# Routing the first feed-forward batch inside the last state-space batch, and router scores in four column tiles

**Trace summary.** One profiled execution on the slowest core, in us unless ns is written; L12 is line 12 of the kernel. 1 busy time (PEld: TensorE's weight loads), 2 busy tenths in 40 slices (PEclk: granted clock), 3 DMA queues, 4 the chain that ended last, 5 costly groups with the idle time before them and its releaser, 6 DMA issues. The chain is left out here.

```text
span 4408.8 us, 180329 instructions
## 1 busy us (share of the span) xinstructions
PE 4032.3 (91%) x76786; PEld 2474.8 (56%) x76786; DVE 3213.8 (73%) x5520; ACT 2316.9 (53%) x5803; POOL 887.4 (20%) x1800
## 2 busy tenths in 40 slices
PE   7999999999999999999999999757878769999999
PEld 4666666666666666666666666523333324444443
DVE  4888888888888888888888888469999971212211
ACT  4667676676766667666676666434344331111110
POOL 1323333332333323233232333000000000000000
PEclk8999999999999999999999999778989889999999
DMA  2212222122221212212122221142323323000000
GB/s 74 69 59 64 69 62 69 54 74 60 66 66 57 76 53 72 69 55 76 55 69 64 66 62 54 40 136 79 89 86 92 82 79 132 10 19 29 0 19 10
DMA packets 133581, 277.34 MB, mean 63 GB/s; under 512 B 20860, under 2 KB 62352, under 8 KB 129328
## 3 DMA queue, kind: packets, MB, share of 16 engines
q1 hardware_dynamic: 132640, 265.61, 19.6%
q10 hardware_dynamic: 144, 0.20, 0.0%
HBM read 235.09 MB, written 30.67 MB: 60 GB/s over the span
## 5 line engine op out<-in xcount | busy, mean ns | idle before, releaser
L421 PE MATMUL a_pb<-a_x_t,a_w_qkv 128*128 128x512 f32 x1536 | 839.5, 638 | 17.0 <-DMA a_x_t<-in_x_t 9.0
L1318 DVE TENSOR_TENSOR a_nq<-a_nq,a_tot 128x512 f32<-128x512 f32 (+1 forms) x768 | 491.2, 681 | 121.7 <-PE a_pb L452 81.4
L1280 DVE SCALAR_TENSOR_TENSOR a_acc<-a_pb,a_taps,a_acc 128x511 f32<-128x511 f32 (+2 forms) x576 | 425.5, 739 | 43.9 <-ACT a_acc L864 14.9
L2010 PE MATMUL m_p_y<-m_h,m_ident 128*128 128x512 f32 x512 | 281.2, 701 | 121.5 <-DVE m_h L2208 121.5
L452 PEld LDWEIGHTS a_pb<-a_nq,a_ks 128*32 128x32 f32 x20480 | 212.7, 111 | 208.1 <-issue 144.5
L2476 PE MATMUL f_pb<-f_x_t,f_w_gu 128*128 128x512 f32 x704 | 308.0, 592 | 0.0
L421 PEld LDWEIGHTS a_pb<-a_x_t,a_w_qkv 128*128 128x128 f32 x1536 | 240.2, 191 | 100.3 <-issue 67.9
L452 PE MATMUL a_pb<-a_nq,a_ks 128*32 128x32 f32 x20480 | 250.5, 200 | 49.6 <-DVE a_nq L1309 35.1
L2530 ACT ACTIVATE f_gate<-f_pb 128x512 f32<-128x512 f32 x132 | 78.8, 597 | 410.6 <-PE f_pb L2476 274.3
L2202 DVE TENSOR_TENSOR_SCAN m_h<-m_da,m_h 128x2048 f32<-128x2048 f32 x64 | 283.2, 4424 | 6.9 <-ACT m_da L2131 1.5
L1682 POOL COPY a_apt<-a_apt_fine 32x256 f32<-32x256 f32 x256 | 100.5, 393 | 910.1 <-DVE a_apt_fine L1336 884.6
(11 more groups left out here) (295 smaller groups left out, 8784.0 us busy)
## 6 DMA issues: line engine op xcount, KB each, us to landing
a_rows<-rows SPq DMA_DIRECT2D x192, 512.0 KB, 3.9
a_amp_sums<-amp_sums SPq DMA_DIRECT2D x64, 508.0 KB, 3.7
attn_o<-a_o_t SPq DMA_DIRECT2D x64, 256.0 KB, 2.6
m_b_rows<-ssm_bc SPq DMA_DIRECT2D x64, 256.0 KB, 3.7
m_c_rows<-ssm_bc SPq DMA_DIRECT2D x64, 256.0 KB, 4.5
m_o_t<-attn_o SPq DMA_DIRECT2D x16, 1024.0 KB, 8.6
a_w_qkv<-in_w_qkv SPq DMA_DIRECT2D x48, 256.0 KB, 2.8
f_w_gu<-in_w_gu SPq DMA_DIRECT2D x3, 1536.0 KB, 19.3
```

Of the source, the lines that this page charges most:

```text
L421: mm = nc.tensor.matmul(pb[:, V_BANK if i == P_V else KQ_BANK], w_qkv[:, i, k], x_t[:, k, b * T:(b + 1) * T], start=(k == 0), stop=(k == D ...
L1280: last = nc.vector.scalar_tensor_tensor(acc[:, i, d:T], src[:, 0:T - d], taps[:, i, 3 - d:4 - d], acc[:, i, d:T], ALU.mult, ALU.add)
L1318: last = nc.vector.tensor_tensor(part, part, spread(blocks, list(part.shape)), ALU.mult)
L2010: nc.tensor.matmul(p_y[:, et], ident[:], h[:, (b * DS + n) % 3, et], start=(n == 0), stop=(n == DS - 1), skip_group_check=True).then_inc(s ...
```

**Old kernel.**

| what | value |
|---|---|
| time, median of 3 | 4391.4 us (4386.33 to 4396.34) |
| profiled execution | 4410.57 us, span 4408.8 us |
| TensorE busy, whole span | 4032.3 us (91%) |
| VectorE busy, whole span | 3213.8 us (73%) |
| 2885 to 3050 us (state space, batch 0) | TensorE 120.23, VectorE 138.42 of 165 us, clock 0.85 |
| 3400 to 3575 us (state space, batch 3) | TensorE 135.25, VectorE 170.49 of 175 us, clock 0.91 |
| 3575 to 3635 us (end of state space) | TensorE 27.67, VectorE 36.41 of 60 us, clock 0.68 |
| 3635 to 3663 us (start of feed-forward) | TensorE 17.79, VectorE 5.23 of 28 us, clock 0.65, DMA 353 GB/s |
| 3700 to 3800 us (items of batch 0) | TensorE 100 of 100 us, clock 0.99 |
| VectorE's routing instructions | 0.2 to 0.4 us each, the two masks and two shares 0.42 us each |
| TensorE's matmuls in column tiles (attention, 128*32 by 128x32) | 20,480 of 200 ns each, 250.5 us busy in all |

**Task.**

```python
x = _layernorm(x + attention(x))                 # 16 heads, delta rule at two rates
x = _layernorm(x + state_space(ctx_1024, x))     # below: ssm
x = _layernorm(x + feed_forward(x))              # below: ffn
...
# ssm, per step: DI = 512 channels, DS = 16 states, gated by silu(z), z = x
dA = jnp.exp(d_t[..., None] * A)
state = state * dA + (d_t * u_t)[..., None] * B_t[:, None, :]
y_t = jnp.einsum('ben,bn->be', state, C_t)
...
# ffn: B, S, D = 4, 512, 512; DFF = 1408; E, K, R = 8, 2, 16; all float32
gate_base = xf @ Wg.T
up_base = xf @ Wu.T
base_out = jax.nn.silu(gate_base) * up_base @ Wd.T
probs = jax.nn.softmax((xf @ Wr.T).astype(jnp.float32), axis=-1)
topw, topi = jax.lax.top_k(probs, K)
expert_w = jnp.sum(jax.nn.one_hot(topi, E, dtype=x.dtype) * topw[..., None], axis=1)
# for each expert e, weighted by expert_w and summed onto base_out:
g_lora = xf @ Ag_e.T @ Bg_e.T * SCALING
u_lora = xf @ Au_e.T @ Bu_e.T * SCALING
h = jax.nn.silu(gate_base + g_lora) * (up_base + u_lora)
d_delta = h @ Ad_e.T @ Bd_e.T * SCALING
```

**Patch.** The routing of batch 0 moves from the feed-forward stage into the state-space stage's batch 3. There x2_t of batch 0 and a_gu are loaded in row 5 into the space of w_in and ctx_t; TensorE issues the scores at step 50 and the two halves of the rank projection at steps 54 and 60; VectorE does the routing instructions at step 58 and, in four pieces that are the instructions of `route`, before the four `add_gated` of the end; TensorE transposes the masks after the last `turn_gated`; ScalarE copies the ranks and shares. w_gu is loaded after the last attention projection into the space of w_o and o_t, which both stages now share. ident, w_r and before are loaded once, in the state-space stage, where TensorE's first wait now also covers w_r and before; they stand behind both ctx_t loads in the queue. The feed-forward stage begins with the items of batch 0; their tiles x2_t, chosen, share and h_base lie in space that both stages share.

For batches 1 to 3 the scores are computed the other way round: w_r, padded to 32 columns, is the weight and x2_t moves with 512 columns. The four chunks of the sum go to four column tiles of TensorE, so that one bank holds four partial sums in 32 partitions each. ScalarE copies them, and four small matmuls with a matrix `fold` add them and turn them after the first output product.

```diff
+        ctx_t = io["soon"][:, 0:4 * T].rearrange("p (q k t) -> p q k t", q=2, k=2)
+        w_in = io["soon"][:, 4 * T:].rearrange("p (k d) -> p k d", k=2)
+        x2_t_0 = io["soon"][:, 0:4 * T].rearrange("p (k t) -> p k t", k=DC)
+        a_gu = io["soon"][:, 4 * T:].rearrange("p (s k r) -> p s k r", s=2, k=DC)
...
+        chosen = du[:, 0].rearrange("p (s k) t -> p s k t", s=2)
+        wide = du[:, 1].rearrange("p q (t r) -> p q t r", t=TT)
+        share = io["shared"][:, 2, 0:2 * T].rearrange("p (s t) -> p s t", s=2)
+        rank_rows = io["shared"][:, 2, 2 * T:4 * T].rearrange("p (s t) -> p s t", s=2)
...
+        w_gu = io["big"][:, 0:2 * DC * DFF].rearrange("p (s k c) -> p s k c", s=2, k=DC)
...
+        SCORE, RANK_U, SHIFT_S, RANK_G = 50, 54, 58, 60
...
                 sp.dma_start(ctx_t[:, 0], io["ctx_t"][2]).then_inc(ctx_in[0], 16)
+                sp.dma_start(w_r[:], io["w_r"]).then_inc(weights, 16)
+                sp.dma_start(before[:], io["before"]).then_inc(weights, 16)
...
+                        if n == 5 and b == B - 1:
+                            sp.wait_ge(projected, (B - 1) * ET)
+                            sp.wait_ge(x2_t_stored, 16)
+                            sp.dma_start(x2_t_0, io["x2_t"][0]).then_inc(soon_in, 16)
+                            sp.dma_start(a_gu, io["a_gu"]).then_inc(soon_in, 16)
...
+                sp.wait_ge(o_sum, B * TT)
+                for at in range(0, FC * P, 3 * P):
+                    cols_of = slice(at, min(at + 3 * P, FC * P))
+                    loaded = io["base_weights"] if at == 0 else io["more_weights"]
+                    sp.dma_start(w_gu[:, :, :, cols_of], io["w_gu"][:, :, :, cols_of]).then_inc(loaded, 16)
...
-                pe.wait_ge(weights, 64)
+                pe.wait_ge(weights, 16 * 6)
...
+                def score():
+
+                    pe.wait_ge(soon_in, 32)
+                    pe.wait_ge(soft_kept, (B - 1) * ET)
+                    for tt in range(TT):
+                        for k in range(DC):
+                            mm = nc.tensor.matmul(p_x[:, 0, tt * E:(tt + 1) * E], x2_t_0[:, k, tt * P:(tt + 1) * P],
+                                                  w_r[:, k, 0:E], start=(k == 0), stop=(k == DC - 1))
+                    mm.then_inc(scores, 1)
+
+                def rank(side):
+
+                    if side == 0:
+                        pe.wait_ge(shifted, 1)
+                    for k in range(DC):
+                        mm = nc.tensor.matmul(p_x[:, side], a_gu[:, side, k], x2_t_0[:, k],
+                                              start=(k == 0), stop=(k == DC - 1))
+                    mm.then_inc(rank_sum, 1)
+
+                def turn_masks():
+
+                    pe.wait_ge(wide_ready, 1)
+                    pe.wait_ge(y_ready, B * ET)
+                    for q in range(4):
+                        for tt in range(TT):
+                            mm = nc.tensor.transpose(p_y[:, q, tt * P:(tt + 1) * P], wide[:, q, tt], ident[:])
+                    mm.then_inc(turned, 1)
...
+                        if b == B - 1 and i == SCORE:
+                            score()
+                        if b == B - 1 and i == RANK_U:
+                            rank(1)
+                        if b == B - 1 and i == RANK_G:
+                            rank(0)
                 for j in range(B * N - ET, B * N):
                     sum_state(j)
                 for lt in range(TT):
                     turn_gated(B - 1, lt)
+                turn_masks()
...
+                def keep_rank(side):
+
+                    act.wait_ge(rank_sum, 2 - side)
+                    nc.scalar.copy(rank_rows[:, side], p_x[:, side]).then_inc(rank_ready, 1)
+
+                def exp_shifted():
+
+                    act.wait_ge(shifted, 1)
+                    nc.scalar.activation(probs[:, 1], probs[:, 0], ACT.Exp).then_inc(exped, 1)
+
+                def keep_share(slot):
+
+                    act.wait_ge(turned, 1)
+                    nc.scalar.copy(share[:, slot], p_y[:, 2 + slot]).then_inc(share_ready, 1)
...
+                keep_rank(1)
+                exp_shifted()
+                keep_rank(0)
                 deviation(2 * B - 1)
                 norm_2(B - 1)
                 for k in range(DC):
                     keep_x2_t(B - 1, k)
+                    if k < 2:
+                        keep_share(k)
...
+                def shift_scores():
+
+                    dve.wait_ge(scores, 1)
+                    s = p_x[:, 0, 0:TT * E].rearrange("p (t e) -> p t e", e=E)
+                    nc.vector.tensor_reduce(probs[:, 2, :, 0], s, AX_X, ALU.max)
+                    dve.drain()
+                    nc.vector.tensor_tensor(probs[:, 0], s, spread(probs[:, 2, :, 0:1], [P, TT, E]),
+                                            ALU.subtract).then_inc(shifted, 1)
...
+                def choose():
+
+                    dve.wait_ge(turned, 1)
+                    dve.wait_ge(rank_ready, 2)
+                    for slot in range(2):
+                        for side in range(2):
+                            last = nc.vector.tensor_tensor(chosen[:, side, slot], rank_rows[:, side],
+                                                           p_y[:, slot], ALU.mult)
+                    last.then_inc(chosen_ready, 1)
...
+                        if b == B - 1 and i == SHIFT_S:
+                            shift_scores()
                 times_c(B * DS - 1)
                 finish(B - 1)
                 gate(B - 1)
-                for lt in range(TT):
+                for lt, between in enumerate((share_of_sum, compare_shares, rank_shares, widen_masks)):
+                    between()
                     add_gated(B - 1, lt)
                 moments(2 * B - 1, x1)
                 scales(2 * B - 1)
+                choose()
...
-                for dst, src in ((w_r, "w_r"), (a_gu, "a_gu"), (ident, "ident"), (before, "before")):
-                    sp.dma_start(dst[:], io[src]).then_inc(first_weights, 16)
-                sp.dma_start(x2_t[:, 0], io["x2_t"][0]).then_inc(x2_t_in, 16)
-                for at in range(0, FC * P, 3 * P):
-                    cols = slice(at, min(at + 3 * P, FC * P))
-                    loaded = base_weights if at == 0 else last_weights
-                    sp.dma_start(w_gu[:, :, :, cols], io["w_gu"][:, :, :, cols]).then_inc(loaded, 16)
-                    if at == 0:
-                        for dst, src in ((b_gu, "b_gu"), (a_d, "a_d")):
-                            sp.dma_start(dst[:], io[src]).then_inc(lora_weights, 16)
+                for dst, src in ((b_gu, "b_gu"), (a_d, "a_d"), (fold, "fold")):
+                    sp.dma_start(dst[:], io[src]).then_inc(lora_weights, 16)
                 sp.dma_start(w_d[:], io["w_d"]).then_inc(last_weights, 16)
                 sp.dma_start(b_d[:], io["b_d"]).then_inc(last_weights, 16)
...
-                pe.wait_ge(first_weights, 16 * 4)
-
-                def score(b):
-
-                    pe.wait_ge(x2_t_in, 16 * (b + 1))
-                    if b:
-                        pe.wait_ge(h_ready, b * NI)
+                def score_parts(b):
+
+                    pe.wait_ge(x2_t_in, 16 * b)
+                    pe.wait_ge(h_ready, b * NI)
+                    for k in range(DC):
+                        at = slice(k * P // DC, (k + 1) * P // DC)
+                        mm = nc.tensor.matmul(pb[at, SCORES], w_r[:, k], x2_t[b % 2][:, k], start=True, stop=True,
+                                              tile_position=(0, at.start))
+                    mm.then_inc(part_sum, 1)
+
+                def score_sums(b):
+
+                    pe.wait_ge(part_kept, b)
                     for tt in range(TT):
-                        for k in range(DC):
-                            mm = nc.tensor.matmul(pb[:, SCORES, tt * E:(tt + 1) * E], x2_t[:, b % 2, k, tt * P:(tt + 1) * P],
-                                                  w_r[:, k], start=(k == 0), stop=(k == DC - 1))
+                        mm = nc.tensor.matmul(pb[:, SCORES, tt * E:(tt + 1) * E], parts[:, tt * P:(tt + 1) * P], fold[:],
+                                              start=True, stop=True)
                     mm.then_inc(scores, 1)
...
-                score(0)
-                rank(0)
-                turn(0)
...
-                        elif j == 2:
-                            pe.wait_ge(share_ready, 2 * b + 2)
-                        if n == 3:
-                            pe.wait_ge(chosen_ready, b + 1)
+                        elif b and j == 2:
+                            pe.wait_ge(share_ready, 2 * b)
+                        if b and n == 3:
+                            pe.wait_ge(chosen_ready, b)
                         if b == 0:
                             if n == 0:
                                 pe.wait_ge(base_weights, 16)
                             if n == 3:
-                                pe.wait_ge(lora_weights, 16 * 2)
```

(146 more changed lines are left out.)

21 lines of the change are left out of this document (9 added, 12 removed).

**After the run.** New time over old: 0.9946, so faster.

The changed kernel takes 4371.76 us (median of six, 4367.39 to 4379.3) where the kernel before takes 4393.87 us (median of six, 4386.33 to 4407.93). The ratio is 0.9946 with a 95% interval of 0.9925 to 0.9968, which is 14 to 33 us less. Of that, 12.3 us lie in the attention stage, which the change does not touch: the state-space stage's first load is issued at 2872.57 us here and at 2884.89 us before, and in the other profiles of this study between 2880.04 and 2885.76 us. So stages are compared from that load on: 1494.4 us after, 1523.9 us before, 29.5 us less.

A forecast was written before the change was run, and what follows sets the result against it. The prediction took TensorE to bound the feed-forward stage, never idle from the first item. Its terms summed as 28 - 5 - 3 - 2 - 1 + 5 = 22 us gained, hence 4370 us, with a range of 4359 to 4383 us.

The forecast's parts named there:

- The boundary: Between state-space stage and first feed-forward item: the 28.2 us of loading and routing batch 0 vanish, 28 us gained.
- Slow clock moved to the first items: First feed-forward items: scores and ranks no longer warm the clock, so 5 us of slow clock move here.
- Scores of batches 1 to 3: Feed-forward stage: column-tiled scores near 1 us plus a fold of another, instead of about 3.8 us; 5 us gained.
- The later start of the state-space stage: State-space start: TensorE's 43.4 us wait also covers two more ctx_t loads, and VectorE waits for TensorE; 3 us lost.
- the score and rank matmuls among the scans: State-space batch 3: scores and ranks fall after the last projection, where TensorE waits for the scan; 1 us lost.
- The end of the state-space stage: State-space end: VectorE gets some 6 us of routing, most fitting into its waits for the transposes; 2 us lost.
- The strongest way to a slower kernel: First item group at half clock, doubling its 20.60 us, plus some 15 us on VectorE: 4399 us; slower by over 0.2%, 0.03.

**Why the prediction was right, and which terms were off.**

The prediction gave 4370 us, 22 us less than before, and 4371.76 us was measured, 22.1 us less by the medians. The main cause is the one it named. Before the change the first item started 28.2 us after the feed-forward stage's first load: TensorE waited 9.2 us, in the end for x2_t of batch 0 to land, and the scores, ranks and masks with the gaps between them took the other 19.0 us. After the change the whole stretch is 0.04 us. With the routing alone put back, and its inputs still loaded early, the first item started 20.3 us after the stage's first load; the 1.3 us above 19.0 us are the ranks, which took 10.03 us instead of 8.72 us. So about two thirds of the stretch was the routing chain and one third the loads ahead of it. The loads of w_gu took none of it, since TensorE went from the masks to the first item without a pause. But with the routing early and only these loads put back, the first item waited 7.0 us for them, so they had to move too.

Term by term, by the profiles:

- **The boundary, predicted 28 us gained:** 28.2 us. Right: nothing else of the stage stood ahead of the items, and no item waited for w_gu.
- **Slow clock moved to the first items, predicted 5 us lost:** 1.9 us here, and 2.9 us in the three runs whose first group took 23.48 to 23.55 us. The step took all that the scores and ranks of batch 0 lost against those of later batches (3.2 and 1.9 us) for warming that the items would now have to do. But the scores, matmuls that move 8 columns, ran at 0.50 for their whole 7 us; the clock rose only behind them. By the numbers, what moved is the part of the ranks, which move 512 columns like the items: they lost 1.9 us before, and the first items, at 0.92 on average over 22.6 us, lose 1.9 us now. With the routing alone put back, the scores again took 6.98 us at 0.50, the ranks 10.03 us at 0.71, and the first items 20.60 us at 1.00.
- **Scores of batches 1 to 3, predicted 5 us gained:** 9.5 us, mis-sized. The scores' own time was right: 3.5 to 3.8 us became 1.8 us. What the step left out is the clock behind them. In two batches of three the output product behind the old scores ran at 0.78 and 0.86 and took 12.57 and 11.24 us; behind the new ones it runs at 1.00 and takes 9.64 us. The old form alone put back cost 9.5 us, with 11.24 us in all three batches. The wide form in one tile kept the clock at 1.00 though it was as long as the old scores, so it is the form of the scores and not their time that counts; which part of the form is not shown. The four tiles side by side are worth 7.65 us of the three batches.
- **The later start of the state-space stage, predicted 3 us lost:** 3.6 us from first to last scan. TensorE's first wait there now also covered w_r and before, which stood in the queue behind two ctx_t loads; it took 46.9 us instead of 43.4 us. With the two small loads put ahead of the large ones the wait took 43.2 us, and the scans were back within 0.5 us of before. In the other kernels with the longer wait and the routing the scans took 702.5 to 702.9 us. So the late start cost 2.4 to 3.1 us, near the 3 us predicted, and the score and rank matmuls among the scans, for which the prediction counted 1 us more, about 0.5 us.
- **The end of the state-space stage, predicted 2 us lost for VectorE's routing:** 2.8 us in this profile, but only 0.6 us of it is the routing, where the last and longest piece does not fit into the wait for a transpose (6.5 us from the start of the first add to that of the last instead of 5.9 us). The rest is TensorE's clock: the last sums took 8.83 us against 7.13 us, the first transposes 1.11 us against 0.65 us. Of the four other kernels with the same routing there, three needed 43.3 to 43.4 us for this end, 0.6 us more than the 42.7 us before, and one 45.5 us. Why the clock was lower there in two of the five is not shown. The two with the longer end had the shorter first group of items (22.53 us), the three others the longer one (23.48 to 23.55 us).

So the terms of the profile add up to 29.5 us and not to 22 us: two terms were off by 7.6 us on the same side. The measured interval, 14 to 33 us, holds both sums, and the attention stage, whose end lay between 2872.57 and 2885.76 us in the profiles though its work is the same, leaves the time too uncertain to tell them apart. The profiled execution of the kernel before, 4410.57 us, was also slower than all six runs that its median comes from. That the median fell within 2 us of the prediction is therefore in part luck. The strongest way to a slower kernel, the first group of items at half clock throughout, did not come: it lost 1.9 to 2.9 us of a possible 20.6 us.

The Trainium skill, "TensorE: Matmul & The Clock Gate", section "Measured speedup vs the span model", gives 2.38 times for three column tiles and 3.07 times for four row tiles. Neither is the packing of this kernel, so no run here tests these two figures. Four column tiles gave 3.55 times here (3.55 us in one tile, 1.00 us in four).

**What to carry to other kernels.**

A chain of small dependent steps at the start of a stage costs its full length when the stage's main engine can do nothing else (19.0 us of routing here, and 9.2 us of waiting for its input); look for slack in the stage before to put it in, and move the loads of what comes next with it, or the engine waits for those instead. When a wait gains another load, look at where that load stands in the queue: two small ones behind large ones cost 2.4 to 3.1 us here. Price a small-matmul step by the rows behind it too, since the clock of the large matmuls that follow can depend on its form (9.64 us or 11.24 to 12.57 us for the same product here).

**What the runs showed of the hardware that was not expected.**

- Matmuls that load 128 columns of weights to move 8 went with a low granted clock: 0.50 throughout 7 us in which TensorE was busy for 6.96 us, and 0.78 to 0.86 in the product behind 3.5 to 3.8 us of them, in five of six such places (two of three before, three of three with the old scores put back).
- In four of the five places the clock was still 0.99 or 1.00 in the scores themselves and fell only in the product behind them, to 0.86. In the fifth, the first of the kernel before, it was 0.89 in the scores already, and 0.78 behind them.
- The eight wide score instructions, with 32 columns of weights and 512 moving columns, took 3.55 us in one column tile and 1.00 us in four.
